# Cross attention: the low half of P transposed's first quarter on VectorE instead of ScalarE and GpSimd

### Which function is being tuned?

```python
def _L1_xattn_ref(x, context, Wq, Wkv, null_kv, Wout, ln_scale, ln_bias):
    q = _split_heads(jnp.einsum('bnd,df->bnf', x, Wq))
    kv = jnp.einsum('bmc,cf->bmf', context, Wkv)
    k, v = jnp.split(kv, 2, axis=-1)
    k, v = (_split_heads(k), _split_heads(v))
    ...                                   # one null key and value in front
    sim = jnp.einsum('bhid,bhjd->bhij', q * scale, k)
    attn = jax.nn.softmax(sim, axis=-1)
    out = jnp.einsum('bhij,bhjd->bhid', attn, v)
    ...                                   # times Wout, layer norm
```

### Which lines change?

VectorE computes lo of quarter 0 from the bank, as it does for quarters 1 to 3, and as the first of the four. ScalarE's f32 copy and GpSimd's subtraction are gone; GpSimd's loop waits for the hi copy of quarter 0 instead. TensorE's transposes wait for the lo of the quarter that had the bank, quarter 0 included. The counts of the semaphore follow.

```diff
         def n_low(u, g):
-            return 3 * u + g
+            return 4 * u + g + 1
...
             for u in range(H3):                      # GpSimd
-                pool.wait_ge(sem("pT_32"), u + 1)
-                if u >= 2:
-                    pool.wait_ge(sem("pv_ps"), u - 1)
-                sub(pT_lo[u % 2][:, 0:4, :].rearrange("p a b -> p (a b)"), pT_32[u % 2],
-                    pT_hi[u % 2][:, 0:4, :].rearrange("p a b -> p (a b)")).then_inc(sem("pT_lo_pool"), 1)
+                pool.wait_ge(sem("pT_hi"), 4 * u + 1)
...
                     before = t - 3                   # TensorE, p_turn
-                    if before % 4 == 0:
-                        pe.wait_ge(sem("pT_32"), before // 4 + 1)
-                    else:
-                        pe.wait_ge(sem("pT_lo"), n_low(before // 4, before % 4))
+                    pe.wait_ge(sem("pT_lo"), n_low(before // 4, before % 4))
...
                 for g in quarters:                   # TensorE, pv
-                    if g == 0:
-                        pe.wait_ge(sem("pT_lo_pool"), u + 1)
-                    else:
-                        pe.wait_ge(sem("pT_lo"), n_low(u, g))
+                    pe.wait_ge(sem("pT_lo"), n_low(u, g))
...
                 if 1 <= u <= H3:                     # VectorE
+                    pT_low(u - 1, 0)
                     pT_low(u - 1, 1)
                     pT_low(u - 1, 2)
...
-                if g == 0:                           # ScalarE, pT_high
-                    if u >= 2:
-                        act.wait_ge(sem("pT_lo_pool"), u - 1)
-                    copy(pT_32[u % 2], bank(4 + t % 3)).then_inc(sem("pT_32"), 1)
```

More of the change, by code:

```diff
@@ L192, in perceiver_kernel @@
         pT_hi = [at(176, [NCH, 128], F16), at(152, [NCH, 128], F16)]
-        pT_32 = [wq_sb[:, 512 * i:512 * i + 512] for i in range(2)]
         pT_lo = [at(180, [NCH, 128], F16), at(156, [NCH, 128], F16)]
```

### What did one profiled run look like?

The page is one execution under the profiler, slowest core; times in us unless marked ns, Lnnn a source line. Parts: engine busy times, 40 slices in busy tenths (PEclk is TensorE's granted clock), DMA queues, the critical chain, the costliest instruction groups (busy, mean ns, idle before and its releaser), DMA issues.

```text
span 349.3 us, 5978 instructions; the slowest of 8 cores (343.2 to 349.3 us)
## 1 busy us (share of the span) xinstructions
PE 285.9 (82%) x2289; PEld 181.0 (52%) x2289; DVE 266.2 (76%) x542; ACT 212.4 (61%) x430; POOL 134.8 (39%) x120
## 2 busy tenths in 40 slices
PE   4567986779999999999898877899879889927596
PEld 4453443335645455555435644566646557705395
DVE  4745979884898988974698898858897787594554
ACT  2144671366999999976585667656666666303232
POOL 2174779044453535430004443312433333994000
PEclk9868898989999999999999999969996996985579
DMA  7998001212313122100031020200002020040000
GB/s 119 257 302 331 15 1 57 65 60 62 120 64 120 62 92 91 60 2 0 2 101 80 3 90 2 75 17 0 2 1 92 0 74 19 24 158 0 2 2 7
DMA packets 7662, 22.97 MB, mean 66 GB/s; under 512 B 897, under 2 KB 1874, under 8 KB 7634
## 3 DMA queue, kind: packets, MB, share of 16 engines
q1 hardware_dynamic: 7634, 22.59, 20.5%
HBM read 22.56 MB, written 0.03 MB: 65 GB/s over the span
## 4 chain that ended last, share of the span: by engine, by line
PE 41%; DVE 27%; ACT 19%; issue 8%; DMA 4%; SPq 1%; ACTq 0%; DVEq 0%
PE ps L388 34%; ACT arena L1259 12%; PE ps L391 7%; DVE arena L808 6%; DVE unit_s L1130 4%; DMA arena<-in_ctxT 4%; DVE nmax L816 3%; DVE unit_s L816 3%; ACT arena L1390 2%; DVE newton L816 2%; ACT arena L1418 2%; SPq L223 1%; DVE arena L812 1%; DVE cmp L808 1%; DVE newton L812 1%
## 5 line engine op out<-in xcount | busy, mean ns | idle before, releaser
L388 PE MATMUL ps<-arena 128*128 128x512 f16 (+8 forms) x1200 | 152.6, 284 | 18.0 <-DVE arena L808 11.8
L1259 ACT ACTIVATE arena<-ps 128x512 f16<-128x512 f32 (+5 forms) x185 | 103.3, 572 | 66.7 <-PE ps L391 35.0
L388 PEld LDWEIGHTS ps<-arena 128*128 128x128 f16 (+3 forms) x1200 | 87.2, 109 | 68.0 <-DVE arena L808 18.5
L808 DVE TENSOR_TENSOR arena<-ps,arena 128x512 f16<-128x512 f32 (+1 forms) x149 | 100.4, 689 | 10.4 <-ACT arena L1259 6.8
L296 POOL TENSOR_TENSOR arena<-arena 128x512 f16<-128x512 f32 (+2 forms) x39 | 61.7, 1583 | 14.3 <-ACT arena L1259 11.7
L296 POOL TENSOR_TENSOR arena<-wq_sb,arena 128x512 f16<-128x512 f32 x16 | 19.4, 1210 | 104.0 <-ACT wq_sb L1259 104.0
L1130 DVE TENSOR_REDUCE unit_s<-ps 128x1 f32<-128x512 f32 (+1 forms) x48 | 41.3, 865 | 9.8 <-PE ps L388 9.7
L391 PE MATMUL ps<-cst,arena 128*128 128x128 f32 x265 | 41.8, 306 | 1.5 <-ACT arena L1469 1.2
L1418 ACT ACTIVATE arena<-ps,nmax 128x1024 f32<-128x1024 f32 x32 | 35.6, 1114 | 9.8 <-DVE nmax L816 9.7
L388 PE MATMUL ps<-arena,q_hh 128*128 128x512 f16 x64 | 26.1, 408 | 17.5 <-ACT arena L1418 17.1
L1259 ACT ACTIVATE arena<-arena 128x512 f16<-128x512 f32 (+4 forms) x43 | 29.3, 699 | 15.6 <-DMA arena<-in_Wkv 9.8
(11 more groups left out here) (201 smaller groups left out, 300.8 us busy)
## 6 DMA issues: line engine op xcount, KB each, us to landing
arena<-in_w SPq DMA_DIRECT2D x16, 512.0 KB, 3.3
arena<-in_w SPq DMA_DIRECT2D x8, 768.0 KB, 4.4
arena<-in_ctxT SPq DMA_DIRECT2D x4, 512.0 KB, 11.8
arena<-in_Wkv SPq DMA_DIRECT2D x2, 512.0 KB, 12.1
arena<-in_Wkv SPq DMA_DIRECT2D x1, 1024.0 KB, 13.3
arena<-in_k_w SPq DMA_DIRECT2D x1, 512.0 KB, 8.2
arena<-in_v_wT SPq DMA_DIRECT2D x1, 512.0 KB, 9.4
wq_sb<-in_Wq SPq DMA_DIRECT2D x1, 512.0 KB, 11.2
```

What stands on the lines that cost most here:

```text
L388: return pe.matmul(o, lhsT, rhs, start=start, stop=stop, **k)
L808: return dve.tensor_tensor(o, a, b, op)
L1259: return act.activation(o, i, ACT.Copy, scale=scale)
```

### What were the times without the change?

| | |
|---|---|
| time, median of 3 | 351.1 us (349.9 to 351.19) |
| profiled execution, span of the slowest core | 349.3 us (cores 343.2 to 349.3) |
| busy: TensorE / VectorE / ScalarE / GpSimd | 82% / 76% / 61% / 39% |
| mean granted TensorE clock, die 0 / die 1 | 0.914 / 0.913 |
| f32 copy of quarter 0 on ScalarE | 16 times, median 592 ns |
| subtraction of quarter 0 on GpSimd | 16 times, median 1163 ns |

### Faster or slower?

New time over old: 1.0159, so slower.

| | before | changed |
|---|---|---|
| time, median | 350.5 us (348.1 to 351.19, 4 runs) | 356.86 us (354.69 to 360.07, 4 runs) |
| ratio to before | | 1.0159, 95% interval 1.0082 to 1.0236 |
| profiled execution, span of the slowest core | 349.3 us | 353.5 us (its own time 355.4 us) |
| one head of the cross attention at full clock | 7.39 us | 7.51 us |
| the two heads in which GpSimd splits no weights | 6.46 us | 6.63 us |

The ratio leaves out the two of the four changed runs in which one die lagged; the other two took 354.69 and 355.4 us. The kernel became 1.6% slower, by an interval that leaves out no change at all but not 2%; beside 13 further runs of the kernel before (median 351.09 us) those two are 1.1% slower. 368 us had been predicted, 4.9% slower than 351.1.

A forecast was written before the change was run, and what follows sets the result against it. The prediction took VectorE's maximum, ScalarE's exponential and TensorE's scores as the limiting cycle of each cross attention head. It summed 351.1 + 15 (new wait) + 2 (half-clock heads) = 368 us, range 362 to 376.

The forecast's parts named there:

- TensorE's third group of transposes waits for VectorE, 1.0 us per head, 15 us in all: Cross attention: quarter 3's transposes wait for VectorE's subtraction of quarter 0; next scores at 203.9 instead of 202.89 us, plus 14 to 15 us.
- the 2.4 us that had been read: Forecast stall of TensorE before quarter 3's transposes: from about 199.8 us until VectorE's first subtraction ends at about 202.2.
- ScalarE's copy and GpSimd's subtraction lie beside the cycle, so taking them away gives nothing directly: Cross attention loop: ScalarE's f32 copy and POOL's subtraction lie outside the limiting cycle, so their removal gives no direct gain.
- the cycle that the same forecast had named as the limit: Cross attention, one head per 7.39 us: VectorE's maximum, ScalarE's exponential and TensorE's scores.
- Half-clock stretches add 2 us: Where 12 transposes take 2.75 us against 1.53, a stall adds more than 1.0 us; two or three heads, 2 us.
- It could end not slower if the stall were absorbed and the half-clock stretches went, 349 us: TensorE's 1.47 us idle and freed ScalarE and POOL time absorb the stall, idling removes half-clock stretches; faster 0.02, same 0.02.

### Why was the prediction wrong: the direction held, one term was missing?

**The change slowed the kernel by 1.6% (ratio 1.0159, 1.0082 to 1.0236) because a gain and a loss nearly cancelled.** The gain: GpSimd's subtraction had lengthened small VectorE operations that the next exponential waits for, and taking it away is worth 3.9%. With the subtraction moved to VectorE, but the bank freed by ScalarE's copy as before, the kernel took 337.4 us against 351.1 (ratio 0.9611). The loss: TensorE's new wait costs 5.5%, about 18 to 19 us (1.0159 less 0.9611, times 351; by the times, 355.05 less 337.4).

The four combinations, in microseconds per head at full clock (from the start of one head's exponential to that of the next), from four kernels:

| | bank freed by ScalarE's copy | bank freed by VectorE (new wait) |
|---|---|---|
| GpSimd subtracts quarter 0 | 7.39 (before) | 8.26 (copy and subtraction put back) |
| GpSimd does not | 6.65 (wait taken away) | 7.51 (changed) |

- **"TensorE's third group of transposes waits for VectorE, 1.0 us per head, 15 us in all": held.** The wait costs 0.87 us per head beside the subtraction and 0.86 us without it. The trace showed it in each of the 16 heads. TensorE stood for 1.54 us and not for the 2.4 us that had been read: with the subtraction gone, VectorE is done with the row maximum earlier and comes to quarter 0 earlier. With the copy and the subtraction put back beside the wait, it stood for 2.28 us, and that kernel took 382 us and not 368; so the sum was too small for a kernel with the wait alone, by its clock and its ends.
- **"ScalarE's copy and GpSimd's subtraction lie beside the cycle, so taking them away gives nothing directly": this is the step that failed.** It held for ScalarE's copy at full clock: put back alone it left a head at 7.53 us (the one run took 358.87 us, with more half-clock heads). It was false of the subtraction. GpSimd's two subtractions per head (quarter 0, and weights of the last stage) each held a VectorE operation on two 128x1 columns, and these close the row maximum, on the cycle that the same forecast had named as the limit. The first took 0.86 us before and 1.04 after, as the weight split now meets it, against 0.15 in heads without a split; the last took 1.09 us before and 0.16 after. That is 0.75 us less per head, and 7.39 less 6.65 is 0.74. Put back into a scratch beside the new wait, the subtraction turned 7.53 into 8.26 us per head. The rows were there to be read: three operations of one form and of 128x1 elements took 0.86, 0.14 and 1.09 us, and the two long ones ended within 0.03 us of GpSimd's. The prediction looked at who waits for whom by semaphores, and a hold has none: it shows as a longer operation, not as idle time.
- **"Half-clock stretches add 2 us": not seen in the result.** Of the heads 1 to 14 on eight cores, 18 of 112 were lengthened by half clock (1.2 GHz instead of 2.4) in the changed kernel and 24 before. Each cost more (about 9.1 us against 7.51, and 8.3 against 7.39 before), and the two balanced: against the same heads at full clock they cost 3.8 us per core in both kernels, by estimate. More of it came where TensorE stood longer: with 2.28 us of idle per head, the granted clock from 190 to 260 us was 0.79 to 0.84 over the cores, and by estimate 14 of the 25 us that this kernel's heads took more are the clock; with 0.72 us it was 1.00. The two kernels between are not set apart: 1.47 us and 0.93 to 0.95 before, 1.54 us and 0.91 to 1.00 in the changed kernel. The Trainium skill ("TensorE: Matmul & The Clock Gate", What's actually happening) describes a gate that lets through a part of the clock pulses by how busy the array has been; the two outer kernels agree in direction (on core 0 TensorE was busy for 63.8 of 70 us at 1.00, and for 56.3 us at 0.83).
- **The ends were left out.** Over the 14 middle heads, gain and loss balance to 0.3 us (105.44 us before, 105.75 in the changed kernel), so the measured loss lies at the two ends: 2.4 us at the first head and 2.8 us behind the last head's first exponential. With the copy used for the first and last head only, the kernel took 353.1 us (ratio 1.0045, 1.0017 to 1.0074), and the first head was back at 7.88 us: there it was the wait. Of the 2.8 us at the other end, about 0.5 are half-clock stretches, 0.8 the last head's wait and 0.4 went only when no head had the wait; about 1.0 stayed even then. In that last part VectorE does the last quarter 0 behind a normalisation, and its subtraction from the copy took 1.64 us beside GpSimd's weight split instead of 0.69; how much of it the moved work costs by itself is open.
- **"It could end not slower if the stall were absorbed and the half-clock stretches went, 349 us":** the time came out between this and the forecast, but by neither reason. The stall was not absorbed (it costs 0.86 us per head). The freed ScalarE time gave a head nothing; the freed GpSimd time did, by its effect on VectorE.

What stays open: which small operation a hold falls on was read from the overlaps in time alone, and no kernel moved GpSimd's weight split, which still holds one operation per head (1.04 us in the changed kernel). The two heads in which GpSimd splits no weights, 6.63 us against 7.51, point to what that would be worth.

### What carries over to other kernels?

Before calling an engine's work "off the path", look for operations of one form whose durations differ by several times, and set their ends beside the ends of what GpSimd runs; a hold shows as a long small operation, and moving the GpSimd work can matter more than the work's own length. When work goes from one engine to another, list what each semaphore that it fires released early: here the copy's cheap service was to free a PSUM bank, and keeping that alone made a kernel 3.9% faster than before out of a change that was 1.6% slower. Check the first and the last turn of a loop by themselves, where an in-order engine has other work ahead of the moved operation.

### What did the runs show of the hardware?

- A GpSimd subtraction with two SBUF operands (1.15 us) holds a VectorE operation whose two tensor inputs lie in SBUF until it ends, however small: 128x1 operations took 0.86 to 1.09 us instead of 0.14 to 0.16, with ends within 0.03 us. A VectorE maximum, whose one input is in PSUM, was not held: in the cross attention of the kernel before, on eight cores, the 29 maxima of one bank that started while a GpSimd subtraction ran took 0.68 to 0.69 us, as the others did. In the Trainium skill, "SBUF — State Buffer", SBUF: two separate sides, VectorE and GpSimd share a pair of SBUF ports as "an **exclusive lock**, not a bandwidth split", and VectorE needs it for two SBUF inputs, against a GpSimd operation that reads SBUF; the traces agree, with those ends within 0.03 us.
- Granted clock from 190 to 260 us, over the eight cores, beside TensorE's longest regular idle per head at full clock: 1.00 at 0.72 us of 6.65; 0.93 to 0.95 at 1.47 us of 7.39; 0.91 to 1.00 at 1.54 us of 7.51; 0.79 to 0.84 with 2.28 us of idle, where a head took 8.26 us at full clock and half of the heads took 9.6 us or more. No kernel changed the idle alone, so that it set the clock is not shown.
